# Six of 782 gathered blocks are fetched by SyncE, row by row, instead of by GpSimd

## The edit

GpSimd leaves out blocks 154, 270, 386, 502, 618 and 734. SyncE copies their 128 indices each into a row of a scratch tensor, loads such a row into `row_src`, and for each index reads it into a register and issues a DMA of one 1 KB row of `table` to `side` in device memory; four or five of these stand between two relays. A later DMA moves the whole block from `side` to its slot of `ring`. The relay loop is unrolled and its counts allow for the missing gathers.

```diff
--- before.py
+++ after.py
@@ -37,6 +37,8 @@
 GATHERED_AHEAD = 4
 ROUTED = NT - 5
 FULL = NB - 2
+ROWS_EVERY = 116
+BY_ROWS = [ROWS_EVERY * (k + 1) + 38 for k in range(6)]
 PAIRS = NB // 2
 assert NE <= FULL * P
 PAIR_ROWS = 2 * P
@@ -808,6 +810,7 @@
         lnv = sb("lnv", [P, 2])
         seed = sb("seed", [P, 2])
         mark = sb("mark", [P, 1])
+        row_src = sb("row_src", [1, P], I32)
         score = sb("score_l", [P, E])
         rest = sb("rest_l", [P, E])
         pick = sb("pick_l", [P, 1])
@@ -825,6 +828,7 @@
         var_ok, lnv_ok, seed_ok = map(sem, ("var_ok_l", "lnv_ok", "seed_ok"))
         chain, chain_rs, chain_h, chain_x1, chain_top, both_ok, turn_ok, start_ok = map(sem, (
             "chain", "chain_rs", "chain_h", "chain_x1", "chain_top", "both_ok", "turn_ok", "start_ok"))
+        picked, row_in, side_in = map(sem, ("picked", "row_in", "side_in"))
         moments_ok, momtr_ok, momT_ok, ctx_ok, ctxT_ok, attend_mm = map(sem, (
             "moments_ok", "momtr_ok", "momT_ok", "ctx_ok", "ctxT_ok", "attend_mm"))
 
@@ -882,21 +886,60 @@
 
         @block.sync
         def _(sp):
-            def relay(g, n):
-                for j in range(n // 4):
-                    sp.wait_ge(landed[j], g * 64 + 64)
-                    sp.sem_inc(gathered, 2)
-
-            with sp.Fori(0, FULL // RING) as g:
-                relay(g, RING)
-            relay(FULL // RING, FULL % RING)
+            for k, b in enumerate(BY_ROWS):
+                sp.dma_start(a.row_src[k][:, None], m.src[:, b:b + 1]).then_inc(picked, 16)
+            sp.wait_ge(picked, 16 * len(BY_ROWS))
+            GROUPS = ROWS_EVERY // 4
+            SENT = 8
+
+            def by_pool(step):
+
+                return sum(b not in BY_ROWS for s in range(step % 8, step + 1, 8) for b in range(s * 4, s * 4 + 4))
+
+            def relay(step):
+                sp.wait_ge(landed[step % 8], by_pool(step) * 16)
+                for k, b in enumerate(BY_ROWS):
+                    if b // 4 == step:
+                        sp.wait_ge(side_in, k * 16 + 16)
+                sp.sem_inc(gathered, 2)
+
+            def fetch_row(k, r):
+                row = sp.value_load(row_src[0:1, r:r + 1])
+                row = nc.s_assert_within(row, 0, NP - 1, skip_runtime_bounds_check_because="an index of a row of x")
+                sp.dma_start(a.side[k, r:r + 1], a.table[bass.ds(row, 1)]).then_inc(row_in, 16)
+
+            def send_block(k):
+                b = BY_ROWS[k]
+                sp.wait_ge(freed, (b + 2 - RING) // 2 + CREDIT)
+                sp.dma_start(ring[:, b % RING, :], a.side[k]).then_inc(side_in, 16)
+
+            for k in range(len(BY_ROWS)):
+                sp.dma_start(row_src[:], a.row_src[k:k + 1]).then_inc(picked, 16)
+                sp.wait_ge(picked, 16 * (len(BY_ROWS) + k + 1))
+                if k > 0:
+                    sp.wait_ge(row_in, k * (P * 16))
+                r = 0
+                for step in range(GROUPS):
+                    if k > 0 and step == SENT:
+                        send_block(k - 1)
+                    relay(k * GROUPS + step)
+                    while r < (step + 1) * P // GROUPS:
+                        fetch_row(k, r)
+                        r += 1
+            sp.wait_ge(row_in, len(BY_ROWS) * P * 16)
+            for step in range(GROUPS * len(BY_ROWS), FULL // 4):
+                if step == GROUPS * len(BY_ROWS) + SENT:
+                    send_block(len(BY_ROWS) - 1)
+                relay(step)
             for k in range(FULL % 4 // 2):
-                sp.wait_ge(landed[FULL % RING // 4], FULL // RING * 64 + 32 * (k + 1))
+                sp.wait_ge(landed[FULL % RING // 4], by_pool(FULL // 4 - 8) * 16 + 32 * (k + 1))
                 sp.sem_inc(gathered, 1)
 
         @block.gpsimd
         def _(pool):
             for b in range(GATHERED_AHEAD, FULL):
+                if b in BY_ROWS:
+                    continue
                 if b >= RING and b % 4 == 0:
                     pool.wait_ge(freed, (min(b + 4, FULL) - RING) // 2 + CREDIT)
                 gather(pool, m, a, b).then_inc(landed[b % RING // 4], 16)
@@ -1943,6 +1986,8 @@
         a.__dict__[name] = nc.dram_tensor("in_" + name, v.shape, mybir.dt.from_np(v.dtype), kind="ExternalInput").ap()
     a.table = nc.dram_tensor("table", (NP, D), F32).ap()
     a.edges = nc.dram_tensor("edges", (NEP, 3), F32).ap()
+    a.side = nc.dram_tensor("side", (len(BY_ROWS), P, D), F32).ap()
+    a.row_src = nc.dram_tensor("row_src_d", (len(BY_ROWS), P), I32).ap()
     a.rows = nc.dram_tensor("rows", (NP, D + 2), F32).ap()
     a.spread = nc.dram_tensor("spread", (2 * NP + 1 + P, D), F32).ap()
     a.out = nc.dram_tensor("out", (NP, D), F32, kind="ExternalOutput").ap()
```

## What the kernel has to compute

```python
# N = 6250 nodes, D = 256, 100000 edges, sorted by dst
xn = layernorm(x)
deg = segment_sum(edge_weight, dst, N) + 1.0
dinv = rsqrt(deg)
norm = dinv[src] * edge_weight * dinv[dst]
agg = segment_sum(norm[:, None] * (xn @ W)[src], dst, N) + (dinv * dinv)[:, None] * (xn @ W)
gnn = relu(0.5 * (layernorm(agg + b) * gamma + beta) + 0.5 * xn)
x = x + gnn + linear_attention(xn)        # 8 heads, elu(q)+1, elu(k)+1
x = x + layernorm(x2 + top2_of_16_experts(x2))   # x2 = layernorm(x)
```

## Where the time went without the edit

| | |
|---|---|
| times | 1744.57, 1744.6, 1748.58 us |
| the profiled execution | 1741.82 us, its span 1739.8 us |
| busy in the span | TensorE 1510.5 us (87%), VectorE 1136.9 us (65%), GpSimd 1055.3 us (61%), ScalarE 504.3 us (29%) |
| the 782 gathers | 748.0 us busy, from 203.1 us to about 1193.5 us |
| granted TensorE clock, mean | 0.914 of full speed |

### Its profile

One profiled execution on the slowest core, in us unless ns is written; L12 is line 12 of the kernel. 1 busy time (PEld: TensorE's weight loads), 2 busy tenths in 40 slices (PEclk: granted clock), 3 DMA queues, 4 the chain that ended last, 5 costly groups with the idle time before them and its releaser, 6 DMA issues. The chain is left out here.

```text
span 1739.8 us, 34962 instructions
## 1 busy us (share of the span) xinstructions
PE 1510.5 (87%) x7988; PEld 1227.1 (71%) x7989; DVE 1136.9 (65%) x4097; ACT 504.3 (29%) x1376; POOL 1055.3 (61%) x1099
## 2 busy tenths in 40 slices
PE   7999887788888788888988879888499999999986
PEld 4677665666667666676766767655299999988964
DVE  8999775565666665566666656655865565556658
ACT  4444421111211111121111112111444444434424
POOL 1332277777777777777777777773145555545546
PEclk9999998988988988888998888979899999999999
DMA  8010533333333333333333333333932232254277
GB/s 289 25 37 25 185 104 104 106 104 105 103 105 103 106 103 106 104 104 104 104 105 103 104 104 103 105 105 102 220 121 73 71 122 97 73 165 148 73 234 255
DMA packets 105209, 200.53 MB, mean 115 GB/s; under 512 B 24352, under 2 KB 59808, under 8 KB 105152
## 3 DMA queue, kind: packets, MB, share of 16 engines
q0 software_dynamic: 48240, 131.91, 25.6%
q1 hardware_dynamic: 56624, 67.29, 12.3%
q10 hardware_dynamic: 288, 0.66, 0.1%
HBM read 166.18 MB, written 33.60 MB: 115 GB/s over the span
## 5 line engine op out<-in xcount | busy, mean ns | idle before, releaser
L133 POOL DMA_INDIRECT ring<-table,src x782 | 748.0, 956 | 260.1 <-issue 228.6
L1135 PE MATMUL bank<-ring,hots 128*128 x1372 | 313.5, 383 | 27.4 <-SPq L888 27.4
L1135 PEld LDWEIGHTS bank<-ring,hots 128*128 128x128 f32 x1372 | 262.1, 192 | 73.1 <-issue 36.9
L1135 PE MATMUL bank<-ring,late_hots 128*128 x384 | 142.0, 516 | 119.3 <-SPq L888 110.3
L1636 ACT ACTIVATE one<-bank,b 128x128 f32<-128x128 f32 x424 | 155.8, 368 | 218.4 <-PE bank L1663 193.7
L1663 PEld LDWEIGHTS bank<-one,w 128*128 128x128 f32 x1696 | 207.0, 193 | 8.4 <-issue 2.3
L1663 PE MATMUL bank<-one,w 128*128 128x128 f32 x1696 | 208.1, 276 | 1.5 <-issue 0.9
L1582 POOL DMA_INDIRECT spread<-y,to_x x109 | 109.0, 1000 | 163.7 <-DMA spread<-y,to_x 78.0
L1671 PE MATMUL bank<-w,one 128*128 128x256 f32 x848 | 202.6, 382 | 2.9 <-DVE y L1735 2.9
L1135 PEld LDWEIGHTS bank<-ring,late_hots 128*128 128x128 f32 x384 | 86.6, 245 | 163.7 <-issue 152.1
L1073 ACT ACTIVATE xn<-x,half_s,half_r (+1 forms) x48 | 28.8, 601 | 594.9 <-PE bank L1226 594.9
(11 more groups left out here) (294 smaller groups left out, 2413.7 us busy)
## 6 DMA issues: line engine op xcount, KB each, us to landing
w<-in_w SPq DMA_DIRECT2D x32, 512.0 KB, 4.9
ring<-table,src POOLq DMA_INDIRECT x782, 2.7
got<-spread SPq DMA_DIRECT2D x11, 1024.0 KB, 8.2
rows<-xn SPq DMA_DIRECT2D x1, 6272.0 KB, 25.0
out<-out_c SPq DMA_DIRECT2D x12, 512.0 KB, 4.2
xt<-in_x_cols SPq DMA_DIRECT2D x11, 512.0 KB, 3.5
table<-xn SPq DMA_DIRECT2D x5, 896.0 KB, 6.0
x<-in_x SPq DMA_DIRECT2D x4, 896.0 KB, 11.2
```

Source lines behind the costliest of these rows:

```text
L133: return pool.indirect_dma_start(out=m.ring[:, b % RING, :], out_offset=None, in_=a.table, in_offset=bass.IndirectOffsetOnAxis(ap=m.src[:, ...
L1135: last = nc.tensor.matmul(agg, hot[:, k, :], two[:, k, :], start=False, stop=False)
```

## Forecast, written ahead of the run

GpSimd's gathers were taken to bound the stage where the change acts: 1744.6 - 7.5 = 1737.1 us, with up to 1 us of loss allowed for slowed gathers; predicted 1737.5 us, range 1735 to 1747 us.

## On the chip

The edit hardly moved the run time (-0.39%).

The kernel with the change takes 1738.85 us (median of 11 runs, 1735.46 to 1745.28); the kernel before, in 11 runs beside it, 1746.63 us (1742.45 to 1750.79). The ratio is 0.9961 with a 95% interval of 0.995 to 0.9971: 6.8 us less (0.0039 x 1746.6), and the interval reaches from 5.1 to 8.7 us. The forecast was 7.1 us less (1737.5 against 1744.6 us); the time itself came out 1.35 us above it, as the kernel before also measured 2 us more in this larger set.

A forecast was written before the change was run, and what follows sets the result against it.

The forecast's parts named there:

- What sets the pace: In the gathering stage, GpSimd's gathers set the pace at 1.255 us each; TensorE, busy 84% of it, has room.
- The term 6 x 1.255 = 7.5 us: Six gathers leave GpSimd's path in the gathering stage, so everything behind the last gather starts 7.5 us earlier.
- SyncE's price per row: On SyncE, a row fetch costs 0.6 to 0.9 us, 2.6 to 4.0 us a step, fitting the 5.0 us step.
- The way to the other side: If a row costs SyncE over 1.14 us, TensorE's counts come late: some 1855 us; chance of slower by over 0.3%: 0.20.
- Late relays: SyncE stalls a few us at each change of block; the 32-slot ring and TensorE's waits absorb it, 48 blocks following.
- The traffic: Extra DMA traffic, twice 768 rows beside 100,000, is under 2%; up to 1 us of loss for slowed gathers.
- What lies behind: Everything behind the last gather, the experts' stage too, starts 7.5 us earlier and keeps its length.

## Looking back

### Why the prediction held, and where it missed

**What sets the pace.** It was said that GpSimd's gathers bound the stage, at 1.255 us each, and that TensorE has room. The main cause of the measured 6.8 us is that: six gathers fewer on GpSimd. With the six left out and nothing put in their place the kernel took 1740.0 us, with the whole change 1739.99 us, and the kernel before 1747.39 us (all three with bounds asserted on the loaded counts). The term 6 x 1.255 = 7.5 us and the measured 6.8 us (5.1 to 8.7 us) agree. With 24 blocks left out and fetched by nobody the kernel took 28.7 us less than the kernel before, 1.19 us a gather.

**Software against hardware descriptors.** The Trainium skill, in "DMA: Bandwidth & Descriptors", section "SWDGE vs HWDGE vs iDMA", says that GpSimd's DMAs have their descriptors computed in software by GpSimd's own cores, while hardware generates those of SyncE's DMAs. The trace agrees as far as the kinds of the queues go: with the change the packets of the queue called software_dynamic fell from 48,240 to 47,952 and those of hardware_dynamic rose from 56,624 to 82,940. What a gather costs GpSimd is read from its own rows: 0.95 us busy by the median and 0.30 us until the next.

**SyncE's price per row: the step that missed.** The prediction estimated 0.6 to 0.9 us a row, so 2.6 to 4.0 us in a step of 5.0 us. Measured, a row's instructions are 265 + 37 + 29 + 492 ns, and 128 rows with their 29 relays take 129.3 us when SyncE waits for no gather: 1.01 us a row, 4.46 us a step. The estimate took 0.36 to 0.43 us for the issue, from two loads of the experts' stage (others in the same trace take 0.67 us and more), and the row DMA's is 0.49 us; the rest is the load of the index and what lies between the instructions. It fits all the same, but with a margin of 11% of a step and not of 20 to 48%. That the price, above the whole estimated range, still lay under the 1.14 us that a row may cost was in part luck.

**The way to the other side.** It was named as SyncE falling behind once a row costs more than the 1.14 us that a step leaves for it, to some 1855 us (its terms, 1744.6 + 120 - 7.5 us, add up to 1857). That mechanism is real: with eight blocks by rows instead of six (5.8 rows a step) SyncE's group of 128 rows took 129.7 us where GpSimd's took 109 us, GpSimd waited 176.6 us for slots, and the kernel took 1898.43 us (one run). In the change itself a group spans 115 gathers, 144.3 us, against 130 us of SyncE's own work with the change of block in it, so the margin is 10% of a group.

**Late relays.** The prediction let SyncE stall a few microseconds at each change of block and said that the ring and TensorE's waits absorb it. They do (47 blocks follow the last one fetched by rows, not 48). It did not see the stall at the start: SyncE begins to relay after the six index copies have landed, and TensorE's first block comes 5.9 us later than before (236.6 against 230.7 us). The kernel that leaves the six blocks out and fetches none has TensorE's first block at 232.5 us and is no faster.

**The traffic.** It was put at under 2% more, with up to 1 us of loss. In bytes that holds (200.53 to 201.58 MB). In packets it does not: 105,209 became 131,263, a quarter more, and the DMA engines' share of the stage rose from 0.36 to 0.39. The gathers did not slow down by it (956 ns a gather before, 954 after), and with the row fetches added while all gathers were kept the kernel took 1746.55 us against 1747.39 us, so no run shows the loss that was allowed for.

**What lies behind.** The prediction let the experts' stage keep its length. The traces bear this out only to a few microseconds: from its first DMA to the end of the span it took 529.6 us before and 532.5 us after, and with bounds 532.7 and 536.8 us. In each of these pairs the stage starts earlier than the end gains (6.0 and 8.3 us against 3.1 and 4.2 us). These are single executions; the repeated times (6.8 us less, 5.1 at least) leave room for a loss of at most 2.4 us beside the 7.5 us of six gathers, and whether there is one stays open.

What stays open: the change's six transfers from the side tensor into the ring were not tested by themselves, only within the change, which shows no cost beside the kernel that leaves them out too. The last gather starts 9.4 us earlier in the profiled pair, 1.9 us more than six gathers explain; other pairs with the same six gathers removed show 8.6 and 5.7 us, so this is the spread of single executions, and what varies in them was not found.

### What to carry to other kernels

Where one engine's instruction count sets a stage's pace, moving a few of them to an idle sequencer brings nearly their full price, start to start (here 1.255 us, not the 0.95 us of busy time: 24 left out brought 28.7 us, where 24 x 0.95 would be 22.8), even at a poor exchange: 129 us of SyncE's time for 1.255 us of GpSimd's. Price the helper from its whole sequence per item, the loads and register work too, and compare it with the period of the pacing engine; a helper that also hands on counts sets the pace once its work outlasts that period. Six groups of 130 us in periods of 144 us cost nothing that was measurable, eight in periods of 109 us cost 151 us; where between them the cost begins was not measured.

### What the hardware showed that was not expected

- A DMA of one 1 KB row from device memory to device memory makes 32 packets. With the row fetches added and nothing else changed for the DMAs, the queue of SyncE's DMAs grew from 56,624 to 82,076 packets, by 25,452; 768 x 32 are 24,576, and the 876 that are left are 146 for each of the six sets of 128 indices, copied piece by piece and loaded again. The six transfers of a block into the ring add 144 each (82,940 in the change). The Trainium skill, in "DMA: Bandwidth & Descriptors", section "Why a DMA increments its semaphore by 16 and not by 1", says that a copy is spread over the largest number of engines up to 16 that divides the slowest dimension, each with a descriptor for the semaphore behind its data; by that rule 256 elements would go as 16 pieces with 16 more descriptors, an estimate of 32 in all, and the count agrees.
- The six index copies, 128 pieces of 4 bytes each, took SyncE 6.37 us to issue, 1.06 us each, where a row DMA takes 0.49 us, and SyncE waited 13.6 us more until they had landed.
- Reading one index from memory into a register took SyncE 0.265 us (median of 768).
